# Four graph layers on one core: adjacency products of layers 0 and 3 in f16 halves, other work moved between engines and steps

## The diff under test

The adjacency is copied once for each graph into two f16 halves (`a16`, kept until layer 3 has used it). Layer 0's product becomes three f16 products, with the degree column on the high half of the right side, and layer 3's becomes three f16 products with keys split into `k16`. ScalarE's one copy of 512 columns out of `b_xw0` becomes two of 256 columns; VectorE gets the low halves. The score vectors and biases of layer 1, prepared by VectorE from rows broadcast to all partitions, are prepared by TensorE from small tiles. The norm shift `nb` goes from VectorE (one operation) to GpSimd (two). The order on each engine is written anew, with several operations one step later or earlier, and the loop is one step longer at each end.

```diff
-HI1 = 1
-SCORES = 0
-BIAS = 3
+SCORES = 1
+BIAS = 2
+NA = DOT3 - HEAD + 1
-FIRST, LAST = HEAD, G + OUT
+FIRST, LAST = HEAD - 1, G + OUT + 1
+        a16 = sb("a16", [P, NA, 2, P], F16)
-        s0 = sb("s0", [P, 2, 2 * D + 1])
+        s0 = sb("s0", [P, 2, D])
+        s0_hi = sb("s0_hi", [P, 2, D + 1], F16)
+        s0_lo = sb("s0_lo", [P, 2, D], F16)
+        k16 = sb("k16", [P, 2, 2, ATT], F16)
 # sync engine
-            sp.dma_start(rows1, rows1_in.partition_broadcast(P)).then_inc(w1_loaded, 16)
-            sp.dma_start(w1_f, w1_in).then_inc(w1_loaded, 16)
+            sp.dma_start(w1b_f, w1b_in).then_inc(w1b_loaded, 16)
+            sp.dma_start(wv1_f, wv1_in).then_inc(wv1_loaded, 16)
+            sp.dma_start(cols1[:], cols1_in).then_inc(wv1_loaded, 16)
+            sp.dma_start(rows1[:], rows1_in).then_inc(wv1_loaded, 16)
+            sp.dma_start(w1a_f, w1a_in).then_inc(w1a_loaded, 16)
 # GpSimd
+                if 0 <= s - 2 < G + STAT3:
+                    t = col(s - 2)
+                    pool.wait_ge(rstd_done, s - 1)
+                    for n in (1, 0):
+                        gp.tensor_scalar(nb[:, n, t:t + 1], mv[:, 3 + n, t, 0:1], rstd[:, 3 + n, t:t + 1], -1.0,
+                                         ALU.mult, ALU.mult).then_inc(nb_done, 1)
-                if (g := at(s, L0)) is not None:
+                if (g := at(s - 1, L0)) is not None:
 ...
                     pool.wait_ge(relu0_done, g + 1)
                     gp.tensor_tensor(x[:, g, :], x[:, g, :], s0[:, g % 2, 0:D], ALU.add).then_inc(res_done[0], 1)
 # ScalarE
+                if (g := at(s, HEAD)) is not None:
+                    wait(act, ak_done, g + 1 - NA)
+                    sc.activation(a16[:, g % NA, 0, :], adj[:, g, :], ACT.Copy, scale=A_SCALE).then_inc(a_hi, 1)
                 if (g := at(s, L0)) is not None:
                     act.wait_ge(xw0_done, g + 1)
-                    sc.activation(s0[:, g % 2, 0:2 * D], b_xw0[:], ACT.Copy, scale=1.0 / (X_SCALE * SCALE))\
-                        .then_inc(s0_done, 1)
+                    sc.activation(s0_hi[:, g % 2, 0:D], b_xw0[:, D:2 * D], ACT.Copy, scale=1.0 / SCALE)\
+                        .then_inc(s0_hi_done, 1)
+                if (g := at(s, L0)) is not None:
+                    act.wait_ge(s0_lo_done, g + 1)
+                    sc.activation(s0[:, g % 2, :], b_xw0[:, 0:D], ACT.Copy, scale=1.0 / (X_SCALE * SCALE))\
+                        .then_inc(s0_done, 1)
 # VectorE
+                if (g := at(s, L0)) is not None:
+                    dve.wait_ge(s0_hi_done, g + 1)
+                    v.scalar_tensor_tensor(out=s0_lo[:, g % 2, :], in0=b_xw0[:, D:2 * D], scalar=1.0 / SCALE,
+                                           in1=s0_hi[:, g % 2, 0:D], op0=ALU.mult, op1=ALU.subtract)\
+                        .then_inc(s0_lo_done, 1)
+                if (g := at(s, HEAD)) is not None:
+                    dve.wait_ge(a_hi, g + 1)
+                    v.scalar_tensor_tensor(out=a16[:, g % NA, 1, :], in0=adj[:, g, :], scalar=A_SCALE,
+                                           in1=a16[:, g % NA, 0, :], op0=ALU.mult, op1=ALU.subtract).then_inc(a_lo, 1)
+                if (g := at(s, L3)) is not None:
+                    v.tensor_copy(k16[:, g % 2, 0, :], qk[:, g % 2, ATT:2 * ATT]).then_inc(k_hi, 1)
+                if (g := at(s, L3)) is not None:
+                    v.tensor_tensor(k16[:, g % 2, 1, :], qk[:, g % 2, ATT:2 * ATT], k16[:, g % 2, 0, :], ALU.subtract)\
+                        .then_inc(k_lo, 1)
-                if 0 <= s - 1 < G + STAT3:
-                    t = col(s - 1)
-                    dve.wait_ge(rstd_done, s)
-                    v.scalar_tensor_tensor(out=nb[:, :, t], in0=mv[:, 3:5, t, 0], scalar=-1.0, in1=rstd[:, 3:5, t],
-                                           op0=ALU.mult, op1=ALU.mult).then_inc(nb_done, 1)
-                stats(0, at(s, L0))
+                stats(0, at(s - 1, L0))
-                if s == SCORES:
-                    dve.wait_ge(w1_loaded, 32)
-                    for j in range(2):
-                        for c in range(C):
-                            v.scalar_tensor_tensor(out=prod, in0=wv1_f[:, c, :], scalar=SCALE,
-                                                   in1=bcast[:, j * D:(j + 1) * D], op0=ALU.mult, op1=ALU.mult,
-                                                   accum_out=vcols[:, c, 1 - j:2 - j]).then_inc(v_summed, 1)
 # TensorE
-                    pe.wait_ge(qk_saved, g + 1)
-                    mm(b_l3[:, 2 * ATT:3 * ATT], adj[:, g, :], qk[:, g % 2, ATT:2 * ATT], start=True, stop=True)\
-                        .then_inc(ak_done, 1)
+                    pe.wait_ge(k_lo, g + 1)
+                    split_product(b_l3[:, 2 * ATT:3 * ATT], lambda h: a16[:, g % NA, h, :], lambda h: k16[:, g % 2, h, :],
+                                  True).then_inc(ak_done, 1)
-                    mm(b_ay[:, 0:D + 1], adj[:, g, :], s0[:, g % 2, D:2 * D + 1], start=True, stop=True)\
-                        .then_inc(ay_done, 1)
+                    for h in range(2):
+                        mm(b_ay[:, 0:D + 1], a16[:, g % NA, h, :], s0_hi[:, g % 2, :], start=(h == 0), stop=(h == 1),
+                           skip_group_check=True)
+                    mm(b_ay[:, 0:D], a16[:, g % NA, 0, :], s0_lo[:, g % 2, :], start=False, stop=True,
+                       skip_group_check=True).then_inc(ay_done, 1)
+                if s == SCORES:
+                    mm(b_mix[:, 0:D + 1], ones[:], rows1[:], start=True, stop=True, skip_group_check=True)
 ...
+                    for m in range(C):
+                        for c in range(C):
+                            t = mm(vcols[:, m, :], wv1_f[:, c, m * P:(m + 1) * P], cols1[:, c, 0:2],
+                                   start=(c == 0), stop=(c == C - 1), skip_group_check=True)
```

More of the change, by code:

```diff
@@ L58 @@
 CENTRE_QK2 = 3
-HI1 = 1
-HI2 = 4
-HI3 = 4
+HI1B = 0
+HI1A = 1
+HI2 = 3
+HI3 = 5
 MEAN_V2 = 2
 M2 = 3
-MEAN3 = 4
-BIAS_SUM = 1
-SCORES = 0
-LO1 = 1
-SCORES_LO = 2
-BIAS = 3
+MEAN3 = 3
+SCORES = 1
+LO1B = 0
+LO1A = 0
+BIAS = 2
 SUM_QK2 = 2
 CENTRE_V2 = 3
-LO2 = 4
-CENTRE3 = 4
-LO3 = 7
+LO2 = 5
+CENTRE3 = 3
+LO3 = 10
 XTF = 4 * QUAD
@@ L231, in gnn_stack @@
         w0_lo = sem("w0_lo")
[L233 to L237, removed]
+        w1a_hi = sem("w1a_hi")
+        w1a_lo = sem("w1a_lo")
+        w1b_hi = sem("w1b_hi")
+        w1b_lo = sem("w1b_lo")
+        scores_done = sem("scores_done")
+        score_hi = sem("score_hi")
+        ones_ready = sem("ones_ready")
         score_ready = sem("score_ready")
@@ L257, in gnn_stack @@
         xw0_done = sem("xw0_done")
+        a_hi = sem("a_hi")
+        a_lo = sem("a_lo")
+        s0_hi_done = sem("s0_hi_done")
+        s0_lo_done = sem("s0_lo_done")
         s0_done = sem("s0_done")
@@ L302, in gnn_stack @@
         qk_saved = sem("qk_saved")
+        k_hi = sem("k_hi")
+        k_lo = sem("k_lo")
         ak_done = sem("ak_done")
@@ L460, in _ @@
[L460 to L469, removed]
+                if s == HI1A:
+                    act.wait_ge(w1a_loaded, 16)
+                    sc.activation(w1[0][:, :, 0:2 * D], w1a_f, ACT.Copy, scale=SCALE).then_inc(w1a_hi, 1)
@@ new lines, in _ @@
+                if (g := at(s, TURN1)) is not None:
+                    act.wait_ge(turn1_done, g + 1)
+                    wait(act, xwa_done, g + 1 - XT1)
+                    sc.activation(xt1[:, g % XT1, 0:C, :].rearrange("p c n -> p (c n)"), b_xw1[:, 0:D], ACT.Copy)\
+                        .then_inc(hi1_done, 1)
+                if (g := at(s, MIX1)) is not None:
+                    act.wait_ge(lk_done, g + 1)
+                    wait(act, alpha_done, g - 1)
+                    sc.activation(ex[:, g % 2, :], lk[:, g % 2, :], ACT.Exp, scale=1.0 / PROD).then_inc(ex_done, 1)
@@ new lines, in _ @@
+                stats(1, at(s - 1, RES1))
+                if (g := at(s, DOT3)) is not None:
+                    dve.wait_ge(ak_done, g + 1)
+                    dot(3, g, b_l3[:, 2 * ATT:3 * ATT], qk[:, g % 2, 0:ATT], 1.0 / (8 * PROD * A_SCALE), junk3)
+                aggregate(2, at(s - 1, GATE2))
+                if s == LO2:
+                    dve.wait_ge(w2_hi, 2)
+                    v.scalar_tensor_tensor(out=w2[1][:], in0=w2_f, scalar=SCALE, in1=w2[0][:],
+                                           op0=ALU.mult, op1=ALU.subtract).then_inc(w2_lo, 1)
@@ new lines, in _ @@
+                if (g := at(s - 1, MIX1)) is not None:
+                    dve.wait_ge(tz_done, g + 1)
+                    dve.wait_ge(biased_done, g + 1)
+                    v.scalar_tensor_tensor(out=s1[:, g % 2, 0:D], in0=b_mix[:, 0:D], scalar=rinv[:, g % 2, :],
+                                           in1=s1[:, g % 2, 0:D], op0=ALU.mult, op1=ALU.add).then_inc(h1_done, 1)
+                if RES1 <= s - 1 < G + STAT3:
+                    flat = veps[:].rearrange("p r t -> p (r t)")
+                    one = col(s - 1) - 2 * D12 + D23
```

(172 more changed lines are left out.)

498 lines of the change are left out of this document (200 added, 298 removed).

## The computation

```python
# layer 0 (W: 256 x 512)
agg = einsum('bij,bjf->bif', adj, x) / maximum(sum(adj, -1), 1e-6)
x = layernorm(x + relu(concat([x, agg], 2) @ W.T))
# layer 1 (three powers of a transition matrix)
Xw = x @ Wv + bv
e = leaky_relu((Xw @ aw[:256])[:, None, :] + (Xw @ aw[256:])[:, :, None] + ab, 0.2)
al = adj * exp(e);  T = al / (sum(al, -1) + 1e-12)
x = layernorm(x + relu(x@Wk[0] + bk[0] + T@x@Wk[1] + bk[1] + T@T@x@Wk[2] + bk[2]))
# layer 2
q, k = split(x @ Wqk);  w = (mask / 16) * sum(q * (adj @ (k * mask)), -1)
x = layernorm(x + softmax(w, over nodes) * (x @ Wv))
# layer 3
q, k = split(x @ W_qk.T)           # 64 wide each
w = sum((q @ k.T / 8) * adj, -1)   # = q . (adj @ k) / 8
x = layernorm(x + softmax(w, over nodes) * (x @ W_v.T))
```

## The kernel as it stood

| | before |
|---|---|
| median of three runs | 592.95 us (592.74 to 593.37) |
| profiled execution | 592.25 us, its span 590.3 us |
| TensorE matmul busy | 563.5 us (95%) |
| VectorE busy | 499.7 us (85%) |
| ScalarE busy | 433.2 us (73%) |
| GpSimd busy | 289.5 us (49%) |
| chain that ended last | TensorE 90%, VectorE 4%, ScalarE 2% |

### Its profile

The page is one execution under the profiler, slowest core; times in us unless marked ns, Lnnn a source line. Parts: engine busy times, 40 slices in busy tenths (PEclk is TensorE's granted clock), DMA queues, the critical chain, the costliest instruction groups (busy, mean ns, idle before and its releaser), DMA issues.

```text
span 590.3 us, 14373 instructions
## 1 busy us (share of the span) xinstructions
PE 563.5 (95%) x4163; PEld 412.9 (70%) x4163; DVE 499.7 (85%) x2247; ACT 433.2 (73%) x1163; POOL 289.5 (49%) x412
## 2 busy tenths in 40 slices
PE   6898999999999999999999999999999999999873
PEld 2455677777777777777777777777777777777652
DVE  5867788889888888898989888989888898888774
ACT  4377777777787778777877787778777877777644
POOL 1556554554455445544544454445445544554523
PEclk9699999999999999999999999999999999999997
DMA  8721102020211112121111212121000000000012
GB/s 335 268 85 26 65 8 84 2 90 2 72 56 26 49 54 73 55 72 56 58 37 33 73 55 73 55 73 53 15 7 19 20 19 19 20 19 20 19 37 89
DMA packets 17116, 33.85 MB, mean 57 GB/s; under 512 B 1552, under 2 KB 10000, under 8 KB 16912
## 3 DMA queue, kind: packets, MB, share of 16 engines
q1 hardware_dynamic: 16752, 32.41, 16.7%
q10 hardware_dynamic: 288, 0.52, 0.3%
HBM read 24.54 MB, written 8.39 MB: 56 GB/s over the span
## 4 chain that ended last, share of the span: by engine, by line
PE 90%; DVE 4%; ACT 2%; issue 2%; POOL 1%; POOLq 0%; DVEq 0%; ACTq 0%
PE bank L785 61%; PE bank L871 5%; PE bank L856 4%; PE bank L912 4%; PE bank L845 3%; PE bank L831 3%; PE bank L811 2%; PE bank L822 2%; PE bank L837 2%; PE bank L806 1%; PE bank L779 1%; DVE x L568 1%; POOL x L418 1%; PE bank L909 1%; DVE xt L610 0%
## 5 line engine op out<-in xcount | busy, mean ns | idle before, releaser
L785 PE MATMUL bank<-w_hi,xt 128*128 128x256 f16 (+3 forms) x1792 | 395.9, 296 | 6.8 <-DVE xt L610 4.6
L785 PE MATMUL bank<-w_lo,xt 128*128 128x256 f16 (+3 forms) x896 | 262.1, 296 | 0.0
L785 PEld LDWEIGHTS bank<-w_hi,xt 128*128 128x128 f16 x1792 | 173.6, 100 | 72.4 <-DVE xt L610 6.4
L418 POOL TENSOR_TENSOR x<-x,s 128x256 f32<-128x256 f32 x64 | 46.8, 732 | 189.0 <-ACT s L506 189.0
L785 PEld LDWEIGHTS bank<-w_lo,xt 128*128 128x128 f16 x896 | 87.9, 98 | 41.6 <-issue 0.7
L554 DVE BATCH_NORM_STATS2 bst<-x 128x6 f32<-128x256 f32 x256 | 106.4, 416 | 2.9 <-POOL x L418 2.0
L412 POOL TENSOR_TENSOR rstd<-veps,minus_half 128x4 f32<-128x4 f32 x78 | 80.9, 1038 | 23.6 <-DVE veps L747 16.9
L506 ACT ACTIVATE s<-s 128x256 f32<-128x256 f32 x64 | 26.7, 417 | 70.1 <-DVE s L671 70.1
L568 DVE SCALAR_TENSOR_TENSOR x<-bank,pcol,x 128x256 f32<-128x256 f32 x128 | 60.9, 479 | 6.1 <-PE bank L785 0.3
L421 POOL TENSOR_TENSOR nat<-x,nat 128x256 f16<-128x256 f32 x64 | 43.1, 673 | 37.3 <-ACT nat L528 37.2
L486 ACT ACTIVATE s<-bank 128x512 f32<-128x512 f32 x64 | 38.3, 598 | 29.8 <-PE bank L785 29.7
(11 more groups left out here) (110 smaller groups left out, 1087.2 us busy)
## 6 DMA issues: line engine op xcount, KB each, us to landing
x<-in_x SPq DMA_DIRECT2D x16, 512.0 KB, 4.6
out_x<-x SPq DMA_DIRECT2D x32, 256.0 KB, 2.3
xt_f<-in_x_t SPq DMA_DIRECT2D x15, 512.0 KB, 4.4
adj<-in_adj_t SPq DMA_DIRECT2D x16, 256.0 KB, 4.5
adj<-in_w SPq DMA_DIRECT2D x1, 1024.0 KB, 9.2
x<-in_rows SPq DMA_DIRECT2D x1, 768.5 KB, 7.2
x<-in_w ACTq DMA_DIRECT2D x2, 256.0 KB, 4.5
xt_f<-in_x_t SPq DMA_DIRECT2D x2, 256.0 KB, 4.4
```

What stands on the lines that cost most here:

```text
L418: gp.tensor_tensor(x[:, g, :], x[:, g, :], s0[:, g % 2, 0:D], ALU.add).then_inc(res_done[0], 1)
L785: m = mm(dst, left(a), right(b), start=first and n == 0, stop=last and n == 2, skip_group_check=True)
```

## Timing with the edit

New time over old: 0.9641, so faster.

The kernel after takes 571.55 us (571.17 to 572.25, four runs), against 592.85 us for the kernel before on the same chip: a ratio of 0.9641, 95% interval 0.9625 to 0.9658.

What follows compares the result with a forecast made beforehand. The prediction took TensorE to bound the steady part, with the other engines keeping up. Its terms summed as 593 - 7 (layer 0's product) - 3 (start) + 2 (costs), or 585 us, range 576 to 596.

Steps and rivals of the forecast that it cites:

- The f16 product of layer 0: Steady part, TensorE: three f16 matmuls take 0.33 us against 0.44 for the f32 product, saving 7 us over 64 graphs.
- Layer 3's product: Steady part, TensorE: counted as nothing, being a quarter as wide and going from two passes to three with weight loads.
- the term for the start and the end: Start: less VectorE and DMA preparation gives 2 to 4 us; end: extra steps and later residuals may cost 1 us.
- still fits: Steady step, VectorE: net extra work of 0.3 to 0.4 us goes into 0.95 us of idle time, with little room.
- the 1 to 2 us that were allowed for waits: Steady part: cost of 1 to 2 us for waits from the closer fit of VectorE's work.
- The rival of the forecast: Steady part: VectorE sets the step, 0.15 us more each, about 600 us; slower by over 0.2% had chance 0.17.

## Review

### Why the prediction had the direction right and the size wrong

The main cause, first: the new order of the operations. With the f16 products taken out again and the new order, preparation and norm shift kept, the kernel took 579.49 us, 13.3 us less than before; putting the f16 products into that order brought the other 8 us, to 571.55 us. The same f16 products in the old order made the kernel slower: 637.02 us, and 629.56 us with the norm shift moved and the new preparation. So the order, with the norm shift moved to GpSimd, earned about 10 us by itself (13.3 less the 3.2 us that the new preparation took off alone). In the old order, with the new operations at the places that were tried, the f16 products gained nothing.

1. The f16 product of layer 0 was put at 0.33 us in place of 0.44, or 7 us over 64 graphs. That was right in kind: in the kernel after it takes 0.33 us, and all halves together took 579.49 - 571.55 = 7.9 us off. That 7.9 came so near to 7 is in part luck. The f32 product takes 0.49 us in the new order, where narrow f16 matmuls come ahead of it, so the step lost 0.21 us (8.495 to 8.28), or an estimated 14 us over 64 graphs. Against that, TensorE stood still for 2.3 us more in all than with f32 products (18.9 against 16.6 us, most of it at the end), and the granted clock was lower at both ends (0.91 up to 20 us and 0.96 from 500 to 560 us, where it was 1.00 with f32 products).

2. Layer 3's product was counted as nothing. In the total that held: with this product alone put back to f32 the kernel took 572.12 us. Behind it are two effects that work against each other: the split gains 0.055 us a step, and at the end TensorE waits for 3.8 us on the split keys where it waited for 1.6 us on f32 ones.

3. The step that failed is the term for the start and the end: a gain of "2 to 4 us" from the preparation, and for the operations that move by a step nothing but a cost of "1 us". What came of preparation, moves and norm shift together was 13.3 us. The preparation was sized well: alone it was worth 3.2 us. The moves, at which the forecast had put no gain, are with the norm shift on GpSimd the other 10 us. In the kernel before TensorE stood still for 4.4 us from 20 to 100 us, in the steps where the later layers join and the lists are not yet full, and for 16.1 us after 500 us; in the new order, with the same f32 products, it was 0.01 and 13.4 us. The forecast had no term for these waits, though the trace of the kernel before has them. The largest from 20 to 100 us (us in total, times, longest):

```profile
PE bank L831 <- DVE junk L575: 2.2, 4, 1.0
PE bank L871 <- ACT s L486: 1.8, 4, 0.7
```

The new order with f32 products has no such wait in that stretch, and neither has the kernel after. The first is the transposes of layer 2, which wait until VectorE's row product of layer 2 has left their bank. Once before, then once in the new order with f32 products:

```profile
50.97 0.38 PE L831 MATMUL bank<-ident,nat 128*128 128x128 f16 x4 [0.95 <-DVE junk L575]
```

```profile
51.34 0.39 PE L929 MATMUL bank<-ident,nat 128*128 128x128 f16 x4
50.02 0.42 DVE L607 SCALAR_TENSOR_TENSOR junk<-bank,xm 128x256 f32<-128x256 f32 x1
```

In the new order the row product is over at about 50.4, 0.9 us before TensorE comes to the transposes. After 500 us the largest wait is that of layer 3's products for the low half of their input; the kernel before, the new order with f32 products, and the old order with all parts:

```profile
PE bank L785 <- DVE xt L610: 4.6, 5, 1.2
```

```profile
PE bank L802 <- DVE xt L671: 0.3, 1, 0.3
```

```profile
PE bank L813 <- DVE xt L645: 4.9, 5, 1.2
```

(Other waits behind 500 us are longer in the new order, so that the net there is the 2.7 us.) The last of the three kernels has the norm shift on GpSimd too, and the wait stays; so does that for the row product from 20 to 100 us (2.9 us in 6 waits there). So these waits went with the order and not with the norm shift, as far as a kernel that has the halves as well can show it. What the norm shift is worth apart from the order, no run measured.

4. The argument that VectorE's extra work "still fits", since it had 0.95 us of idle time in a step, was right for the kernel after and wrong as an argument. The extra work was sized too low: by their mean times the new operations add 1.27 us a step and the norm shift gives 0.65 back, 0.62 us net against 0.3 to 0.4. It still fitted; the 1 to 2 us that were allowed for waits did not come in the steady part of the kernel after, where TensorE is busy for all 400 us from 100 to 500 us. But VectorE is busy for 93% of the steady part there (8.28 us a step) and for 91 to 95% in the old order (9.0 to 9.1 us a step), so idle time does not tell the two apart. What differs is where in its list the low half stands. In the old order TensorE comes to layer 0's adjacency product 1.1 us after the product that feeds it, and a high half on ScalarE and a low half on VectorE lie between; it stood still there in every step, for 0.7 us in the one that was read in full. When that one wait was taken away, by feeding the product a low half that had long been made, with the same work on every engine, the time fell from 629.56 to 602.19 us. In the kernel after the product, at 305.68, comes 3.7 us behind the one that feeds it (whose last matmul starts at 301.77 and makes way at 302.0), and the low half is ready 2.4 us ahead of it:

```profile
301.77 0.49 PE L834 MATMUL bank<-w_hi,xt 128*128 128x512 f16 x2
302.92 0.39 DVE L678 SCALAR_TENSOR_TENSOR s_lo<-bank,s_hi 128x256 f16<-128x256 f32 x1
```

The Trainium skill's page "TensorE: Matmul & The Clock Gate" (Architectural detail: the array is 16× 32×32, not 1× 128×128) says that ScalarE's and VectorE's queues are strictly first in, first out. The trace agrees: in the old order VectorE came to the low half, whose input had been there since 305.1, only at 305.77, behind two operations for later graphs, and TensorE stood for 0.7 us at the matmul that needs it.

5. The rival of the forecast, that VectorE, left with little slack, would set the step at about 600 us, came true in the old order only, and larger: 629.56 us with all parts. The engine was the right one, but what held TensorE up there was in the main one place in VectorE's list (27 us) and not the amount of its work. The new lists of the diff are the remedy for it, which the forecast did not see.

### What to carry to other kernels

In a software pipeline across in-order engines, price an added operation by its place in each list, not by the engine's idle share: between two matmuls that stood 1.1 us apart on TensorE, operations on two other engines cost a wait in every step, and 3.7 us apart they cost none, with VectorE about as busy in both. When a diff moves operations by a step, read the fill and the drain of the pipeline as stretches of their own, with the waits of the bounding engine; here 13.3 of the 21.3 us came without any gain in the steady part. And a part that loses by itself may gain with another (the f16 products lost 44 us alone in the old order and gained 8 in the new one), so parts are to be measured both alone and in the final order.

### What the runs showed of the hardware that was not expected

Three f16 products of 64 columns take 0.09 us from start to start (308.30 to 308.39) when they come behind wider matmuls, but the f32 product behind them then takes 0.51 us (308.39 to 308.90). Behind the f32 product of the keys it took 0.48 us, and behind wide f16 matmuls, in the kernel before, 0.43 us; layer 0's f32 product took 0.49 us behind matmuls of 128 columns and 0.44 us behind such of 256. So part of what a short matmul saves shows up on the f32 product behind it.

A TensorE that reads 100 of 100 us busy says little: the kernel before, the kernel after and the new order with f32 products all read so from 100 to 500 us, with steps of 8.46, 8.28 and 8.5 us. The records overlap, so that a stall of 0.7 us was listed as 0.53 us. Starts of the same matmul two steps apart gave the step in every case. The Trainium skill's page "Perfetto Trace Analysis" (Identifying the Most-Contended Engine) says that the matmul busy share is not a good measure of how close a kernel is to roofline; the traces agree in so far as 100% busy went with three different steps.
